# Weighing by values in 8-dimension attention: four column tiles of 32 at once in place of two

## What was changed

`weigh` is called once for each key tile, after the odd step, and issues the matmuls of all four heads; before, it was called at each step for two heads. It runs one key tile behind the scores. It counts `pv_done` once for each key tile, and the waits of ScalarE on it are counted in key tiles. The copy of a group's output stands after step 1 in all three attentions; in "cross" it stood after step 2.

```diff
--- before.py
+++ after.py
@@ -768,7 +768,6 @@
     KT = -(-NK // 128)
     kn = [min(128, NK - 128 * i) for i in range(KT)]
     STEPS = 2 * KT
-    LAG = 3 if cross else 2
     SCALE = float(DH) ** -0.5
 
     cuts = [NK * c // 4 for c in range(5)]
@@ -937,18 +936,17 @@
                                      QZ[:, par, 4 * g + 2 * i:4 * g + 2 * i + 2, :],
                                      start=True, stop=True, skip_group_check=True).then_inc(t_full, 1)
 
-                def weigh(b, G, g, par, s):
-
-                    n, kt, i = G * STEPS + s, s // 2, s % 2
-                    if s == 0:
+                def weigh(b, G, g, par, kt):
+
+                    if kt == 0:
                         if due(G):
                             pe.wait_ge(ot_ready, G)
                         if g == 0:
                             after(pe, b - 1, made.last_values)
-                    pe.wait_ge(e_done, n + 1)
-                    for j in (2 * i, 2 * i + 1):
-                        last = nc.tensor.matmul(psO[j * SLOT:(j + 1) * SLOT, 0:S],
-                                                VA[0:kn[kt], par, kt, 4 * g + j, :], P[0:kn[kt], (g * STEPS + s) % 8, j % 2, :],
+                    pe.wait_ge(e_done, G * STEPS + 2 * kt + 2)
+                    for j in range(HG):
+                        last = nc.tensor.matmul(psO[j * SLOT:(j + 1) * SLOT, 0:S], VA[0:kn[kt], par, kt, 4 * g + j, :],
+                                                P[0:kn[kt], (g * STEPS + 2 * kt + j // 2) % 8, j % 2, :],
                                                 start=(kt == 0), stop=(kt == KT - 1), skip_group_check=True)
                     last.then_inc(pv_done, 1)
 
@@ -1001,18 +999,17 @@
                         us = units(b, g)
                         for s in range(STEPS):
                             scoresT(b, b * 4 + g, g, par, s)
-                            if s >= LAG:
-                                weigh(b, b * 4 + g, g, par, s - LAG)
-                            elif g:
-                                weigh(b, b * 4 + g - 1, g - 1, par, STEPS - LAG + s)
-                            elif b:
-                                weigh(b - 1, b * 4 - 1, 3, 1 - par, STEPS - LAG + s)
+                            if s % 2 and s > 1:
+                                weigh(b, b * 4 + g, g, par, s // 2 - 1)
+                            elif s % 2 and g:
+                                weigh(b, b * 4 + g - 1, g - 1, par, KT - 1)
+                            elif s % 2 and b:
+                                weigh(b - 1, b * 4 - 1, 3, 1 - par, KT - 1)
                             for u in share(us, s):
                                 unit(b, par, u, g)
 
                 over_batches(body)
-                for s in range(STEPS - LAG, STEPS):
-                    weigh(NB - 1, NB * 4 - 1, 3, 1, s)
+                weigh(NB - 1, NB * 4 - 1, 3, 1, KT - 1)
                 for u in post:
                     unit(NB, 0, u, 0)
 
@@ -1021,14 +1018,14 @@
                 def exps(G, g, s):
                     n, kt = G * STEPS + s, s // 2
                     act.wait_ge(t_full, n + 1)
-                    if due(n - 7):
-                        act.wait_ge(pv_done, n - 7)
+                    if due(G * KT + kt - 3):
+                        act.wait_ge(pv_done, G * KT + kt - 3)
                     nc.scalar.activation(P[0:kn[kt], (g * STEPS + s) % 8].rearrange("p j q -> p (j q)"), psB[0:kn[kt], s % 2],
                                          ACT.Exp, scale=SCALE).then_inc(e_done, 1)
 
                 def copy_out(b, G, g):
-                    if due(G * STEPS):
-                        act.wait_ge(pv_done, G * STEPS)
+                    if due(G * KT):
+                        act.wait_ge(pv_done, G * KT)
                     if not (b == 0 and g == 1):
                         take(act, b if g else b - 1, ("FG", (g - 1) % 4))
                     nc.scalar.activation(oT[:], psO[:, 0:S], ACT.Copy).then_inc(ot_ready, 1)
@@ -1052,7 +1049,7 @@
                         us = units(b, g)
                         for s in range(STEPS):
                             exps(b * 4 + g, g, s)
-                            if s == LAG - 1 and not (b == 0 and g == 0):
+                            if s == 1 and not (b == 0 and g == 0):
                                 copy_out(b, b * 4 + g, g)
                             for u in share(us, s):
                                 unit(b, u)
```

## The computation

```python
att = jnp.einsum('bqhd,bkhd->bhqk', q, k) / np.sqrt(D_HEAD)    # 16 heads, D_HEAD = 8
att = jax.nn.softmax(att, axis=-1)                             # 256 queries, 1601 keys in "cross"
out = jnp.einsum('bhqk,bkhd->bqhd', att, v)                    # the weighing by values
```

## Where the time went without the edit

| what | value |
|---|---|
| time, median of 3 runs | 965.94 us (965.59 to 966.17) |
| profiled execution: span of its slowest core (core 4) | 962.2 us |
| spans of its 8 cores | 959.9 to 962.2 us |
| mean granted TensorE clock of that core | 0.942 of full speed |
| PE busy | 840.9 us, 87% |
| VectorE busy | 655.2 us, 68% |
| ScalarE busy | 557.2 us, 58% |
| GpSimd busy | 409.0 us, 43% |

### Profiler output for the unedited kernel

How to read it: one execution, slowest core, us unless ns; L and a number is a source line. 1 busy time by engine, 2 the same in 40 slices (tenths; PEclk the granted TensorE clock), 3 DMA queues, 4 the chain that set the end, 5 groups by cost and what they waited for, 6 DMA issues and landing times. The chain is left out here.

```text
span 962.2 us, 16134 instructions; the slowest of 8 cores (959.9 to 962.2 us)
## 1 busy us (share of the span) xinstructions
PE 840.9 (87%) x5660; PEld 355.5 (37%) x5660; DVE 655.2 (68%) x1348; ACT 557.2 (58%) x1030; POOL 409.0 (43%) x353
## 2 busy tenths in 40 slices
PE   3688867899999999999998479868999999999796
PEld 2344323344444445444445234312223322222342
DVE  3667866788878887888766677677766666751234
ACT  2245662677777886887662037603665665556594
POOL 4523502566666665666656434220311243100263
PEclk9899987999999999999999779957999999999798
DMA  5100001000000000000000100000100012000000
GB/s 164 46 3 7 25 21 47 1 1 1 1 2 1 1 1 1 1 1 1 2 1 13 34 13 12 2 11 5 27 26 26 2 48 64 1 1 1 1 1 11
DMA packets 17518, 15.14 MB, mean 16 GB/s; under 512 B 4596, under 2 KB 13558, under 8 KB 17438
## 3 DMA queue, kind: packets, MB, share of 16 engines
q1 hardware_dynamic: 14800, 11.65, 4.4%
q10 hardware_dynamic: 2638, 2.46, 0.9%
HBM read 12.27 MB, written 0.26 MB: 13 GB/s over the span
## 5 line engine op out<-in xcount | busy, mean ns | idle before, releaser
L1026 ACT ACTIVATE exps<-banks 128x512 f32<-128x512 f32 (+1 forms) x272 | 160.8, 597 | 158.2 <-PE banks L936 156.0
L1547 POOL TENSOR_TENSOR wide_acc<-wide_acc,exps 128x512 f32<-128x512 f32 (+1 forms) x164 | 208.3, 1270 | 89.8 <-ACT exps L1481 78.3
L1115 DVE TENSOR_REDUCE cross_mpart<-banks 128x1 f32<-128x400 f32 (+1 forms) x256 | 138.2, 571 | 73.0 <-PE banks L913 71.0
L1579 DVE TENSOR_REDUCE wide_mpart<-banks 128x1 f32<-128x400 f32 (+1 forms) x256 | 139.0, 572 | 56.6 <-PE banks L1359 44.3
L1481 ACT ACTIVATE exps<-banks 128x512 f32<-128x512 f32 (+1 forms) x208 | 123.3, 597 | 78.4 <-PE banks L1381 66.8
L1393 PE MATMUL banks<-exps,values 128*64 128x256 f32 (+1 forms) x832 | 136.2, 406 | 0.0
L950 PE MATMUL banks<-exps,values 128*32 128x256 f32 (+1 forms) x832 | 129.8, 392 | 0.2 <-ACT cross_oT L1034 0.2
L1380 PE MATMUL banks<-wide_Q,keys 128*128 128x256 f16 (+1 forms) x416 | 103.9, 276 | 2.6 <-issue 1.8
L1381 PE MATMUL banks<-wide_Q,wide_whole 128*128 128x256 f16 (+1 forms) x416 | 103.5, 276 | 0.0
L1359 PE MATMUL banks<-keys,wide_Q 128*128 128x400 f16 (+1 forms) x256 | 83.7, 356 | 20.2 <-DVE wide_mpart L1579 13.7
L479 POOL TENSOR_TENSOR keys<-cross_raw,cross_hi 128x512 f16<-128x512 f32 (+1 forms) x32 | 30.2, 947 | 150.0 <-ACT cross_hi L472 149.6
(11 more groups left out here) (231 smaller groups left out, 1205.3 us busy)
## 6 DMA issues: line engine op xcount, KB each, us to landing
moe_whole<-in_moe_w SPq DMA_DIRECT2D x16, 256.0 KB, 3.0
wide_whole<-in_ctx ACTq DMA_DIRECT2D x1, 768.0 KB
wide_whole<-in_ctx SPq DMA_DIRECT2D x1, 768.0 KB
wide_whole<-in_wide_wk ACTq DMA_DIRECT2D x1, 512.0 KB, 3.9
wide_whole<-in_wide_wv ACTq DMA_DIRECT2D x1, 512.0 KB, 7.0
queries_apart<-room SPq DMA_DIRECT2D x32, 16.0 KB, 1.8
room<-in_wide_wq SPq DMA_DIRECT2D x1, 512.0 KB, 3.5
wide_wo<-in_wide_wo SPq DMA_DIRECT2D x1, 512.0 KB, 3.9
```

Of the source, the lines that this page charges most:

```text
L1026: nc.scalar.activation(P[0:kn[kt], (g * STEPS + s) % 8].rearrange("p j q -> p (j q)"), psB[0:kn[kt], s % 2], ACT.Exp, scale=SCALE).then_in ...
L1115: nc.vector.tensor_reduce(mpart[:, t, j, part:part + 1], k.ps[:, score_banks[ch % AB], 0:cuts[part + 1] - cuts[part]], AX.X, ALU.max).then ...
L1547: nc.gpsimd.tensor_tensor(out[0:kn[t]], out[0:kn[t]], exps_of(p, t)[0:kn[t]], ALU.add).then_inc(p_summed, 1)
L1579: nc.vector.tensor_reduce(mpart[:, t, 1 - i, part:part + 1], k.ps[:, SCORE_BANKS[ch % AB], 0:cuts[part + 1] - cuts[part]], AX.X, ALU.max). ...
```

## Expected

The prediction took TensorE to set the pace where values are weighed, mostly in the cross stage, with ScalarE and VectorE close. Sum: 965.94 - 52 + 10 + 3 - 2 = 925 us, 8 times in 10 between 904 and 956.

## Timing with the edit

The kernel now needs 6.4% less time.

| | before | after |
|---|---|---|
| time, median of 4 runs | 965.77 us | 904.53 us |
| ratio to before, 95% interval | | 0.936 (0.9344 to 0.9376) |
| profiled execution: slowest core | 962.2 us (core 4) | 903.9 us (core 6) |
| profiled execution: all cores | 959.9 to 962.2 us | 895.7 to 903.9 us |

Some executions of any kernel here are slow by several per cent at a lower granted clock on half of the cores, as one of the four after was (971.15 us), and the medians from here on leave them out.

The account below looks back on a forecast made before the run.

Parts of the forecast that it names:

- That TensorE sets the pace: Where 8-dimension heads weigh values, mostly the cross stage: TensorE sets the pace, one weighing step holding it 0.55 us.
- That four column tiles stream side by side: Weighing of a key tile: eight records, four side by side, twice, in about 0.60 us where two steps take 1.10 us.
- The saving for a key tile: Cross stage: 0.50 us saved on each of 104 pairs of steps, 52 us if nothing else binds.
- What would be given back: Cross stage losses: 10 us for close ScalarE and VectorE and uneven scores, 3 us for the earlier output copy.
- VectorE and rhythm: Cross stage: ScalarE and VectorE close to the limit, scores less evenly spaced; 0.10 us a pair given back, 10 us.
- the copy: Group output copy, a step earlier, stands before an exponential and waits for the longer weighing: 3 us lost over the stage.
- The short attentions: The two short attentions before the cross stage: the change gives perhaps 2 us there.
- The way to the other side: Tiles overlap only in pairs, 1.10 us burst, late scores for ScalarE, 0.10 us more a pair: 976 us; chance slower 0.09.

## Review

### Why the prediction was right in its mechanism and too small in its size

The main cause of the result: in the cross stage, which TensorE's work mostly paces, weighing the values of a key tile took 1.30 us of TensorE and now takes 0.66 us, 0.64 us less on each of 104 key tiles, 67 us. Two things make it shorter: four column tiles stream side by side in place of two, and TensorE goes over to column tiles once for a key tile in place of twice. About 52 us of the 67 reached the end, and another 9 us came from the chunked attention, which the same change makes shorter. The whole kernel went from 965.8 to 903.4 us, where 925 us was forecast.

- **That TensorE sets the pace: right in the main.** With each weighing of the new kernel issued twice, TensorE had 0.43 us more for each key tile, 45 us in all, and the stage grew by 32 us. With the maxima taken over half of the keys, VectorE had 46 us less to do in the stage, and the stage shrank by only 5 to 6 us.
- **That four column tiles stream side by side: right.** The eight records of a key tile hold the engine for 0.57 us (0.60 us was forecast); forced onto two column tiles in the same order, they hold it for 0.99 us, and the kernel takes 943.7 us. The Trainium skill, "TensorE: Matmul & The Clock Gate", section "Measured speedup vs the span model", puts each further tile at about 4 ns. This trace shows a little more, 7 ns for each (a median hold of 0.572 us for four tiles and 0.558 us for two), which is as small beside the hold.
- **The saving for a key tile: 0.50 us forecast, 0.64 us measured. This is the step that was mis-sized.** The prediction counted from the start of the weighing to the next matmul (0.55 us) and left out the way in; it also took 0.60 us for the new hold, which came out at 0.57 us. The transposed scores ahead of it are followed after 0.22 us by other scores (as the new order often has it), but only after 0.31 us by the weighing (medians in the cross stage; the 0.31 us is the same before and after). So a visit to the column tiles costs 0.09 us more on the way in, and about 0.14 us inside the hold that is not streaming: of the 0.57 us, the two successive passes account for 0.43 us, the same 0.43 us that doubling the weighing added. That the operands are in f32 does not explain it: where two records of an f32 matmul on the whole array follow the transposed scores, they start after 0.22 us and hold TensorE for 0.22 us (L959, on core 4 after).

```profile
687.39 0.38 PE L935 MATMUL banks<-queries_apart,keys 128*128 128x512 f16 x1
687.61 0.38 PE L959 MATMUL banks<-identity,cross_oT 128*128 128x128 f32 x2
687.83 0.38 PE L935 MATMUL banks<-queries_apart,keys 128*128 128x512 f16 x1
```

Before, a key tile took two visits: 2 x (0.56 + 0.09) = 1.30 us (0.56 us is the median hold of a step's weighing in the cross stage). Now it takes one: 0.57 + 0.09 = 0.66 us. The kernel that made one visit with only two column tiles at a time shows the two savings apart: the stage fell from 237.6 to 216.2 us by the visit (0.22 us each, 23 us, were possible), and to about 185 us by the width. It was not the earlier copy or the lag: the kernel before with these alone took 966.9 us, 1.0018 times its time. The Trainium skill, "TensorEngine Tiling (Array Packing)", section "Key Properties", says that changing the tiling mode drains the engine. The trace agrees in that each visit costs 0.23 us beside its streaming; that a drain is what takes this time, no run here shows.
- **What would be given back: 13 us forecast (10 for VectorE and rhythm, 3 for the copy), about 14 us measured** (67 us possible, 52 to 53 us seen). The sum came out near, with the parts wrong, so its nearness is in part luck: 5 to 6 us of it came back when VectorE's maxima were shortened, and the copy's place costs at most 1.7 us by the kernel before. For a part of the remaining 7 us the traces point to two causes, both in the last group. VectorE has no maxima there, and ScalarE comes to its limit: on core 5 the group took 15.1 us from its first to its last transposed scores, 1.21 us for a key tile, and ScalarE's two exponentials alone need 1.19 us. On core 4 the same group took 17.5 us; the granted clock was 0.52 there from 812 to 819 us, and 1.00 on core 5 throughout the group. No run tests either, and the rest is open.
- **The short attentions: 2 us forecast, 11.8 us measured on core 4 ahead of the cross stage, of which 9 us are due to the change. This was the second wrong size.** The chunked attention has 16 key tiles, 10 us at 0.64 us each, and its copies show 8.8 us (51.8 to 43.0 us, and within 0.5 us the same on every core). TensorE paces that stretch too: its busy time there fell by 7.6 us (45.6 to 38.0 us), and with the weighing held to two column tiles the stretch took 47.7 us. The forecast did not read that stretch.

The rope attention, with as many key tiles, won nothing. These are its stretches between the first and the last copy (stretch, length, then busy time of PE, PEld, DVE, ACT and POOL, granted clock): core 4 before, then core 2 and core 6 after.

```profile
63.30:131.10 67.80, 58.35 (x341) 25.66 (x341) 51.11 (x122) 41.57 (x82) 26.41 (x29) 1.00 0.05 13
```

```profile
61.70:129.60 67.90, 50.76 (x341) 24.43 (x340) 51.16 (x122) 41.48 (x82) 26.40 (x29) 1.00 0.05 13
63.40:135.00 71.60, 55.22 (x341) 26.18 (x342) 51.13 (x122) 41.63 (x82) 26.41 (x29) 0.93 0.04 12
```

With the clock at full speed throughout, TensorE has 7.6 us less to do on core 2 and the stretch stays as long as it was: other engines and their hand-overs pace it, so far as busy times can tell. On the other cores after, it is 68.9 to 71.6 us long, since the granted clock falls to half, 1.2 GHz, for some microseconds in it (on core 6 it is 0.50 from 117.5 to 123.5 us), with TensorE busy for about 75% of the stretch in place of 86%. Before, only core 6 had such a fall in it (70.8 us). The stretch from there to the chunked attention runs code that the change leaves alone, and it follows the clock too: it took 436.9 us on core 4 (granted clock 0.83 from 131 to 180 us) and 439.0 us on core 2 (0.76), and before 440.1 us on core 4 (0.76) and 438.0 us on core 6 (0.83). So the last 3 of the 11.8 us go with the clock and not with the weighing's own time, and with these falls the cores after spread over 895.7 to 903.9 us, where they had lain within 2.3 us. What decides where the clock falls was not tested.

- **The way to the other side, 976 us, if the burst of a key tile stays 1.10 us in one piece**: it needed column tiles that do not overlap beyond pairs. They do; and even held to pairs, with a hold of 0.99 us in one piece, the kernel took 943.7 us and not 976 us, since the second visit was saved.

With the measured sizes in place, the sum of the prediction runs 966 - 67 + 14 - 9 - 1 = 903 us (the 1 us is the stretch behind the cross stage, 69.2 to 68.5 us); the slowest core took 902 to 906 us.

### What to carry to other kernels

When small matmuls in column tiles alternate with full ones, count the visits as well as the streaming: here each visit cost about 0.23 us beside the 0.43 us it streamed, and joining two visits was worth a third of the gain. Read the price of a visit from the start of the matmul ahead of it, against the same matmul followed by one of its own kind. And ask of each stage of the kernel that the code serves, not only of the longest, whether the engine that is relieved sets the pace there. Where it does not, look at the granted clock of each core as well: the rope attention became up to 4 us longer with less work for TensorE.

### What the runs showed of the hardware

- The two passes of an f32 matmul in one column tile follow each other, while those of different tiles run side by side: of eight records in four tiles, four start within 0.02 us and the other four 0.24 us later (the eight span 0.64 us, one of them 0.40 us). The hold was 0.56 us for two tiles, 0.57 us for four, 1.00 us for four tiles twice and 0.99 us for two tiles twice.
- The extra 0.09 us on the way into column tiles appeared whenever the weighing directly followed the transposed scores, whether it came after every step or every second one: median 0.31 us in 205 cases before and in 103 after on core 4. An f32 matmul on the whole array behind the same scores had 0.22 us.
- In the rope attention TensorE's busy share fell from 86% (58.4 of 67.8 us, core 4) to 75% (50.8 of 67.9 us, core 2), and seven of eight cores after had falls of the granted clock to 0.50 in it, for 3 to 10 us in all, against one of eight before.
